# An adaLN layer of RWKV and FP4 SwiGLU: tiles turned by a DMA as two 16-bit planes, joint block scales, and a joint time-mix sum

## The chip, the cores and the metric

One core of one Trainium2 chip runs the whole program. The metric is the device time of one execution in microseconds (us). A core has five engines with their own instruction streams: TensorE (PE, with its weight loads as PEld), VectorE (DVE), ScalarE (ACT), GpSimd (POOL) and SyncE (SP, which here issues nearly all DMAs). They meet only at semaphores.

## The reference, cut to what matters

`x` is 8 sequences of 1024 rows of 512 numbers (f32). Every row goes through an attention-like half and a gated feed-forward half, each behind a layer norm whose result is scaled and shifted by numbers that depend on the sequence.

```python
mod = (_silu(c) @ wmod).reshape(8, 6, 1, -1);  sa, ca, ga, sb, cb, gb = ...
h = _layernorm(x) * (1 + ca) + sa
# attention half: token shift, three projections, a scan over time
shifted = pad(h)[:, :-1]
k, v, r = (mix(h, shifted) @ W.T for the key, value, receptance weights);  r = sigmoid(r)
out_t = (num + exp(first + k_t) * v_t) / (den + exp(first + k_t))
num, den = td * num + exp(k_t) * v_t, td * den + exp(k_t)
x = x + ga * ((r * out) @ Wo.T + bo)
# feed-forward half: inputs and weights rounded to FP4 in blocks of 16 numbers
h = _layernorm(x) * (1 + cb) + sb
x = x + gb * fp4_linear(silu(fp4_linear(h, w_gate)) * fp4_linear(h, w_up), w_down)   # 512 -> 1408 -> 512
```

The rounding takes each block's largest absolute value over 6 as its scale, divides by it, snaps to the grid 0, 0.5, 1, 1.5, 2, 3, 4, 6 and multiplies by the scale again.

## The kernel before

The 8192 rows are 64 tiles of 128 rows (P = 128). A step works on several tiles at different stages at once: in step g, tile g is in the feed-forward half, tile g+1 has its normalised row rounded to FP4, tile g+2 is projected by Wo and gets its second layer norm, tiles g+4 (in pairs, 256 time steps of half of the channels, `CH`) pass the time-mix scan, tile g+5 is mixed with its shifted self, and tile g+6 (`q` in the code) gets its first layer norm and is transposed. `each_step` writes steps -5 to 1 out, runs 7 turns of a hardware loop over 8 steps each (2 to 57), and writes steps 58 to 64 out. On every engine the work stands in the fixed order in which `step` writes it; waits on semaphores are placed by hand.

**First layer norm and turn.** `ln1_load` (SP) fetches a tile into `xa`; DVE takes its statistics, POOL the factors, `ln1_normal` (ACT, L272) normalises it in place. `ln1_transpose` (PE, L281) turns its four 128x128 blocks of f32 by a matmul with the identity into the PSUM bank `ps_t` (bank 7). `ln1_before` and `ln1_now` (ACT, through `ln1_share`, L304) read that bank 24 times with 128 columns each, and write the six scaled versions that the token shift needs.

**One step on PE**, in its order: gate and up products of tile g (`gate_and_up`, 96 matmuls of 352 columns in four quarters, L1288), the Wo projection of g+2 (12 of 512, L1304), the three projections of the pair (72 of 256, L1288), the four transposes of g+6 (L281), the down products of g (`down`, 33 of 512, L1407: 15 in part 0, 18 in part 1).

**Rounding.** `quantise` (DVE) works in eight numbered instructions: 1 the maximum of each block (L362), 2 and 3 the inverse scale (a TENSOR_SCALAR, L364, and a RECIPROCAL, L366, on as many columns as there are blocks, in `ps_t`), 4 the product (L368), 5 and 6 the snap with a square that ACT has made (L370, L372), 7 and 8 the f16 high and low part (L377). It runs for the first half of the hidden row (`q0`, 704 numbers, 44 blocks), for the second (`q1`), and for the normalised row of tile g+1 (`qx`, 512 numbers, 32 blocks; its parts land in `hxl`). POOL makes the scales by `scale_parts`, three instructions for each of the three (L387, L389, L391). SP turns the f16 parts by DMA transposes: `h2l` into `h2T` in two parts for the down products (L833, two DMAs a part), `hxl` into `xT` for the next gate products (L838).

**Time mix.** `wkv_product`, `wkv_scan` (four scans of 256 columns, L1257) and `wkv_quotient` (DVE): four instructions of 256 columns (L1266) add the bonus term to `num` and `den`, for both halves `u` of the channels; then a reciprocal (L1269) and two products (L1271, L1274).

**Buffers and waits around the change.** `ps_t` holds both the turned tile and the inverse scales, so DVE's rounding waits for `hT_s` (ACT has read the turned tile), and PE's transposes wait for `hq_v` and `xq_v` (the scales have been used). `fin` (f32, 512 columns) takes `gb` times the down product (DVE, L1112), POOL adds it to `x2` (L932, `fin_p`), and SP stores it (L851).

## Time and profile before

| what | value |
|---|---|
| time, median of 3 runs | 2257.21 us (2256.62 to 2258.28) |
| the profiled execution | 2257.55 us, span of its records 2255.7 us |
| PE busy | 2143.6 us (95%) |
| PEld busy | 1398.7 us (62%) |
| DVE busy | 2078.7 us (92%) |
| ACT busy | 1335.4 us (59%) |
| POOL busy | 1256.5 us (56%) |
| share of the 16 DMA engines' span, SP's queue | 25.7% |
| granted TensorE clock, mean | 0.977 (0.9 or more in all but the first slices of the span) |

Busy time is the union of an engine's instructions; the ends of pipelined matmuls are modelled, so neighbouring matmuls overlap in the rows, and the time that one costs is the distance from start to start. The chain of waits follows the work that ended last back to the beginning, and names at each step what released it.

### The profile page before, as it was taken

Reading aid. Unit: us, or ns where it says so; the run is one execution under the profiler, and the core shown is the slowest. Engines: PE = TensorE matmul, PEld = TensorE weight load, DVE = VectorE, ACT = ScalarE, POOL = GpSimd, SP = SyncE. Lnnn points to the kernel's source line nnn. Section 1 sums busy time; section 2 is a strip of 40 time slices with the busy share of each in tenths; the row PEclk is TensorE's granted clock in tenths of the full one; section 3 lists DMA queues with packets and bytes.
Section 4 is the critical chain, followed back from the end, with each engine's and each line's share of the span. In section 5 each row is a group of like instructions: output and inputs, shape, how many; then the busy total and the mean of one; then the engine's idle time right before and its main releaser. Section 6 shows DMA issues by size and latency. Waiting matters only on the chain.

```text
span 2255.7 us, 51037 instructions
## 1 busy us (share of the span) xinstructions
PE 2143.6 (95%) x14272; PEld 1398.7 (62%) x14272; DVE 2078.7 (92%) x3238; ACT 1335.4 (59%) x2800; POOL 1256.5 (56%) x1805
## 2 busy tenths in 40 slices
PE   5548999999999999999999999999999999999997
PEld 2235666666666666666666666666666666666654
DVE  8889999999999999999999999999999999999885
ACT  5866665666566656665666566566656665666311
POOL 5535555655665566555555655565556556655431
PEclk8669999999999999999999999999999999999999
DMA  7311222222222222321232222322322222222222
GB/s 245 101 52 30 54 64 56 71 59 66 50 71 63 65 48 53 80 69 45 53 83 64 50 53 64 82 49 55 64 56 71 58 66 50 71 63 60 45 57 47
DMA packets 302456, 146.89 MB, mean 65 GB/s; under 512 B 266928, under 2 KB 266928, under 8 KB 301112
## 3 DMA queue, kind: packets, MB, share of 16 engines
q1 hardware_dynamic: 295200, 143.01, 25.7%
q8 instruction: 127, 2.08, 0.4%
q10 hardware_dynamic: 6944, 0.29, 0.2%
q14 instruction: 185, 1.52, 0.2%
HBM read 63.47 MB, written 16.86 MB: 36 GB/s over the span
## 4 chain that ended last, share of the span: by engine, by line
PE 82%; DVE 9%; issue 4%; POOL 1%; ACT 1%; DMA 1%; DVEq 0%; SPq 0%; POOLq 0%
PE bank L1288 56%; PE bank L1407 18%; PE bank L1304 6%; PE bank L281 1%; DVE amax L362 1%; DVE tq L370 1%; POOL h2l L570 1%; PE bank L752 1%; DMA h2T<-h2l 1%; DVE h L1232 0%; DVE nq L372 0%; DVE bank L366 0%; DVE h2l L377 0%; DMA tab<-in_L_ffn_w_up_dram 0%; ACT bank L382 0%
## 5 line engine op out<-in xcount | busy, mean ns | idle before, releaser
L1288 PE MATMUL bank<-w_gu,xT 128*128 128x352 f16 x5952 | 901.0, 313 | 10.6 <-DMA xT<-hxl 7.7
L1288 PEld LDWEIGHTS bank<-w_gu,xT 128*128 128x128 f16 x5952 | 582.5, 98 | 327.9 <-DMA xT<-hxl 7.9
L1288 PE MATMUL bank<-mixed,w_pr 128*128 128x256 f16 x4608 | 516.0, 273 | 0.0
L1288 PEld LDWEIGHTS bank<-mixed,w_pr 128*128 128x128 f16 x4608 | 452.3, 98 | 66.4
L1407 PE MATMUL bank<-w_dn,h2T 128*128 128x512 f16 x2112 | 469.2, 380 | 6.3 <-DMA h2T<-h2l 6.0
L1407 PEld LDWEIGHTS bank<-w_dn,h2T 128*128 128x128 f16 x2112 | 206.4, 98 | 244.8 <-DMA h2T<-h2l 10.1
L304 ACT ACTIVATE before<-bank,a_before 128x128 f32<-128x128 f32 x768 | 275.1, 481 | 19.0 <-ACT before L297 12.8
L978 ACT ACTIVATE sg<-bank 128x352 f32<-128x352 f32 x256 | 118.1, 462 | 275.7 <-PE bank L1288 274.8
L432 POOL TENSOR_SCALAR st<-st 128x1 f32<-128x1 f32 x128 | 120.8, 944 | 286.6 <-DVE st L428 283.1
L304 ACT ACTIVATE mixed<-bank,a_now 128x128 f32<-128x128 f32 x768 | 278.6, 552 | 0.0
L382 ACT ACTIVATE sq<-h 128x704 bf16<-128x704 f32 x128 | 100.8, 787 | 295.5 <-DVE h L368 295.4
L876 POOL TENSOR_TENSOR mixed<-mixed 128x512 f16<-128x512 f32 x192 | 217.4, 1161 | 4.5 <-ACT mixed L971 4.5
L1269 DVE RECIPROCAL ek<-ek 128x512 f32<-128x512 f32 x64 | 214.6, 3353 | 2.2
L1304 PE MATMUL bank<-w_pr,rw 128*128 128x512 f16 x768 | 178.2, 382 | 8.7 <-POOL rw L910 8.7
L910 POOL TENSOR_TENSOR rw<-th,rw 128x512 f16<-128x512 f32 x64 | 78.7, 1230 | 153.3 <-ACT rw L998 153.3
L1232 DVE SCALAR_TENSOR_TENSOR h<-bank,sg 128x352 f32<-128x352 f32 x256 | 131.9, 516 | 19.1 <-ACT sg L978 16.8
L946 POOL COPY carry<-num 128x2 f32<-128x2 f32 x64 | 19.0, 297 | 225.8 <-DVE den L1257 225.8
L1049 ACT ACTIVATE th<-bank 128x512 f32<-128x512 f32 x64 | 38.5, 601 | 177.1 <-PE bank L1288 177.1
L391 POOL TENSOR_TENSOR slo<-sneg,shi 128x44 f16<-128x44 f32 (+1 forms) x192 | 125.5, 653 | 27.4 <-POOL shi L389 21.8
L1304 PEld LDWEIGHTS bank<-w_pr,rw 128*128 128x128 f16 x768 | 75.5, 98 | 92.3 <-issue 11.6
L370 DVE SCALAR_TENSOR_TENSOR tq<-sq,h 128x704 f32<-128x704 bf16 x128 | 114.0, 890 | 17.5 <-ACT sq L382 17.5
L971 ACT CAST mixed<-mixed 128x512 f16<-128x512 f32 x192 | 106.3, 618 | 36.2 <-DVE mixed L1238 36.2
(117 smaller groups left out, 3126.0 us busy)
## 6 DMA issues: line engine op xcount, KB each, us to landing
xa<-in_L_attn_x_dram SPq DMA_DIRECT2D x64, 256.0 KB, 2.7
x<-in_L_attn_x_dram SPq DMA_DIRECT2D x64, 256.0 KB, 2.8
out_dram<-x SPq DMA_DIRECT2D x64, 256.0 KB, 2.0
tab<-mod_dram SPq DMA_DIRECT2D x8, 1024.0 KB, 4.7
w_dn<-in_L_wmod_dram SPq DMA_DIRECT2D x4, 1024.0 KB, 7.4
h2T<-h2l SPq DMA_TRANSPOSE x256, 2.8
tab<-in_L_ffn_w_gate_dram SPq DMA_DIRECT2D x11, 256.0 KB, 3.4
tab<-in_L_ffn_w_up_dram SPq DMA_DIRECT2D x11, 256.0 KB, 4.0
```

The lines of the kernel that those rows point to most:

```text
L304: nc.scalar.activation(dst[:, m, k, :], ps_t[:, k * P:(k + 1) * P], ACT.Identity, scale=table[:, m, 0, k, at_seq(seq)], bias=table[:, m, 1 ...
L370: ins = nc.vector.scalar_tensor_tensor(tmp, sq[:, 0:n], C0, src, ALU.add, ALU.add)
L391: nc.gpsimd.tensor_tensor(l_, n_, h_, ALU.subtract).then_inc(s, 1)
L432: nc.gpsimd.tensor_scalar(st[:, 8:9], st[:, 7:8], EPS, None, ALU.add).then_inc(s, 1)
L876: nc.gpsimd.tensor_tensor(kin[:, m, 1, :, at:at + P], now[:, m], kin[:, m, 0, :, at:at + P], ALU.subtract).then_inc(kinl_p, 1)
L971: nc.scalar.copy(kin[:, m, 0, :, at:at + P], now[:, m]).then_inc(kinh_s, 1)
L978: nc.scalar.activation(sg[:, i % 2, :], bank[2 * (i % 2)][:, 0:PIECE], ACT.Silu, scale=1.0 / (SQ * SW)).then_inc(sg_s, 1)
L1232: nc.vector.scalar_tensor_tensor(h2[:, half, at:at + PIECE], bank[2 * (i % 2) + 1][:, 0:PIECE], 1.0 / (SQ * SW), sg[:, i % 2, :], ALU.mult ...
L1269: nc.vector.reciprocal(ek[:, :, :], ek[:, :, :]).then_inc(wkv_v, 1)
L1288: last = nc.tensor.matmul(out, left[k][a], right[k][b], start=(k == 0 and i == 0), stop=(k == n - 1 and i == 2))
L1304: last = nc.tensor.matmul(ps_o[:, :], rw[:, cp, a, k, at:at + P], w_pr[:, 3, b, k, :], start=(k == 0 and i == 0), stop=(k == KC - 1 and i ...
L1407: last = nc.tensor.matmul(ps_o[:, :], h2T[:, a, k, :], w_dn[:, b, k, :], start=(k == 0 and i == 0), stop=(k == IC - 1 and i == 2))
```

## The change

Three edits, all in the steady steps.

1. **Tiles 6 to 63 are turned by a DMA instead of by PE** (`by_planes`; tiles 0 to 5 stay as they were). A DMA transpose moves 16-bit elements, so ACT first splits the normalised f32 tile into its low and its high 16 bits (`ln1_split`: one copy of 128x1024 u16 with stride 2 from `xa` into `row16`, behind the fourth silu of the step). SP turns the two planes by one DMA transpose of eight 128x128 blocks into `fin16` (`ln1_planes`, behind the store of the finished tile and ahead of part 1 of `h2T`). ACT joins them back into `xa` (`ln1_join`, between the Exp and the Tanh of the time mix). `ln1_share` then reads the turned tile from `xa` instead of PSUM. `row16` is the buffer that was `hxl` and `fin16` the one that was `fin`, so DVE's last two rounding instructions of the row wait for `split_in`, and its `fin` instruction waits for the join (`ln1_t`). PE's transposes and their waits go. DVE's waits for `hT_s` ahead of its block scales go with them.
2. **One inverse scale for half and row.** DVE takes the maxima of the first half and of the row one after the other, and then makes both inverse scales by one TENSOR_SCALAR and one RECIPROCAL of 76 columns (`inverse_both`) instead of two of each (44 and 32 columns). Its `gated(g, 2)` moves ahead of instructions 5 and 6 of the first half. POOL makes both sets of scales in three instructions instead of six.
3. **One bonus instruction for both sums.** `num` and `den`, and the terms that are added to them, now lie side by side (`sums`, `terms`), so that `wkv_quotient` has two instructions of 512 columns instead of four of 256.

```diff
+PLANES = 6
...
+        terms = sb("terms", [P, 2, 2, CH], F32)
+        ekv, ek = terms[:, :, 0, :], terms[:, :, 1, :]
+        sums = sb("sums", [P, 2, 2, CH + 1], F32)
+        num, den = sums[:, :, 0, :], sums[:, :, 1, :]
+        row16 = sb("row16", [P, 2, H], U16)
+        hxl = row16[:, :, :].bitcast(F16)
+        fin16 = sb("fin16", [P, 2 * H], U16)
+        fin = fin16[:, :].bitcast(F32)
+        planes = row16[:, :, :]
+        planes_T = fin16[:, :].rearrange("p (a n) -> p a n", a=2)
...
         def ln1_load(sp, n):
             if past(later(n, -2)):
-                sp.wait_ge(ln1_t, nth(sp, ln1_t, later(n, -2)))
+                if by_planes(later(n, -2)):
+                    sp.wait_ge(hT_s, nth(sp, hT_s, later(n, -2)))
+                else:
+                    sp.wait_ge(ln1_t, nth(sp, ln1_t, later(n, -2)))
...
+        def by_planes(n):
+            return not isinstance(n[0], int) or n[1] >= PLANES
+        def halves(v):
+            return v.bitcast(U16).rearrange("p (n a) -> p a n", a=2)
+        def ln1_split(act, n):
+            act.wait_ge(ln1_s, nth(act, ln1_s, n))
+            act.wait_ge(xt_in, nth(act, xt_in, later(n, -6)))
+            nc.scalar.copy(planes, halves(xa[:, n[1] % 2, :])).then_inc(split_s, 1)
+        def ln1_planes(sp, n):
+            sp.wait_ge(split_s, nth(sp, split_s, plane(n)))
+            sp.dma_start_transpose(planes_T.rearrange("p a (k n) -> p (a k) n", n=P),
+                                   planes.rearrange("p a n -> p (a n)")).then_inc(split_in, 16)
+        def ln1_join(act, n):
+            act.wait_ge(split_in, nth(act, split_in, plane(n)))
+            nc.scalar.copy(halves(xa[:, n[1] % 2, :]), planes_T).then_inc(ln1_t, 1)
+        def tile_T(n):
+            return xa[:, n[1] % 2, :] if by_planes(n) else ps_t[:, :]
...
                         sp.dma_start(tile_of(ot, o), x2[:, o[1] % 4, :]).then_inc(stored[o[1] % 4], 16)
+                    if runs(q) and by_planes(q):
+                        ln1_planes(sp, q)
                     transposes(1, 5, IC)
...
+                        if runs(n):
+                            pool.wait_ge(xq_v, nth(pool, xq_v, n, 1))
+                        scale_parts(pool, NBH + NB if runs(n) else NBH, 1, SQ, hq_p, lambda k: count(hq_p, g, k))
...
                         silu(g, 3)
+                        if runs(q) and by_planes(q):
+                            ln1_split(act, q)
                         square_half(g, 1)
...
                         nc.scalar.activation(ek[:, :, :], both(ps_k), ACT.Exp, scale=1.0 / (SX * SW)).then_inc(exp_s, 1)
+                    if runs(q) and by_planes(q):
+                        ln1_join(act, q)
...
+                    def inverse_both():
+                        dve.wait_ge(hq_v, nth(dve, hq_v, g, 1))
+                        dve.wait_ge(xq_v, nth(dve, xq_v, n, 1))
+                        blocks = slice(NBH, 2 * NBH + NB)
+                        nc.vector.tensor_scalar(ps_t[:, blocks], amax_w[:, blocks], TIE / 6.0, TINY, ALU.mult, ALU.max).then_inc(hq_v, 1)
+                        dve.wait_ge(hq_v, nth(dve, hq_v, g, 2))
+                        nc.vector.reciprocal(ps_t[:, blocks], ps_t[:, blocks]).then_inc(hq_v, 1)
...
                         if past(later(n, -1)):
                             dve.wait_ge(xt_in, nth(dve, xt_in, later(n, -1)))
+                        if runs(q) and by_planes(q):
+                            dve.wait_ge(split_in, nth(dve, split_in, plane(q)))
                         qx(7)
...
+                        if runs(n5) and by_planes(n5):
+                            dve.wait_ge(ln1_t, nth(dve, ln1_t, n5))
                         nc.vector.scalar_tensor_tensor(fin[:, :], ps_o[:, :], 1.0 / (SQ * SW), tab[:, 4, :],
...
+                    for u in range(2):
+                        dve.wait_ge(wkv_v, nth(dve, wkv_v, p, 4 + u))
+                        nc.vector.scalar_tensor_tensor(terms[:, u, :, :], terms[:, u, :, :], bonus[:, oc + u:oc + u + 1],
+                                                       sums[:, u, :, 0:CH], ALU.mult, ALU.add).then_inc(wkv_v, 1)
...
-                    if runs(q) and j >= -1:
+                    if runs(q) and j >= -1 and not by_planes(q):
                         transpose_tile()
```

DVE, the rounding of the first half and of the row in step 1, between the second and the third `gated` (L1232 before, L1322 now). Before:

```order
L1232 SCALAR_TENSOR_TENSOR h<-bank,sg 128x352 [waits sg_s,gu_t]
L362 TENSOR_REDUCE amax<-h 128x44 [waits h2_v,hT_s]
L364 TENSOR_SCALAR bank<-amax 128x44 [waits hq_v]
L366 RECIPROCAL bank<-bank 128x44 [waits hq_v]
L368 TENSOR_TENSOR h<-h,bank 128x704 [waits hq_v]
L362 TENSOR_REDUCE amax<-hx 128x32 [waits hT_s,aff_p]
L364 TENSOR_SCALAR bank<-amax 128x32 [waits xq_v]
L366 RECIPROCAL bank<-bank 128x32 [waits xq_v]
L368 TENSOR_TENSOR hx<-hx,bank 128x512 [waits xq_v]
L370 SCALAR_TENSOR_TENSOR tq<-sq,h 128x704 [waits hq_s]
L372 SCALAR_TENSOR_TENSOR nq<-sq,tq 128x704 [waits hq_v]
L1232 SCALAR_TENSOR_TENSOR h<-bank,sg 128x352 [waits sg_s,gu_t]
```

DVE at the same place now:

```order
L1322 SCALAR_TENSOR_TENSOR h<-bank,sg 128x352 [waits sg_s,gu_t]
L408 TENSOR_REDUCE amax<-h 128x44 [waits h2_v]
L408 TENSOR_REDUCE amax<-hx 128x32 [waits aff_p]
L1166 TENSOR_SCALAR bank<-amax 128x76 [waits xq_v,hq_v]
L1168 RECIPROCAL bank<-bank 128x76 [waits hq_v]
L414 TENSOR_TENSOR h<-h,bank 128x704 [waits hq_v]
L1173 TENSOR_TENSOR hx<-hx,bank 128x512 [waits hq_v]
L1322 SCALAR_TENSOR_TENSOR h<-bank,sg 128x352 [waits sg_s,gu_t]
L416 SCALAR_TENSOR_TENSOR tq<-sq,h 128x704 [waits hq_s]
L418 SCALAR_TENSOR_TENSOR nq<-sq,tq 128x704 [waits hq_v]
L423 TENSOR_TENSOR h2l<-nq,shi 128x704 [waits hq_v,hq_p,ht_in1,ht_in0]
```

Two of the four small instructions are gone, and the third `gated` no longer stands between instruction 6 (L418) and instruction 7 (L423) of the first half.

SP, its queue in step 1, from the first part of `h2T` to the turn of the row (`hxl` before is `row` now). Before:

```order
L833 DMA_TRANSPOSE h2T<-h2l 128x5x128 [waits hq_v,dn_t]
L833 DMA_TRANSPOSE h2T<-h2l 128x5x128 [waits hq_v]
L851 DMA out_dram<-x 128x512 [waits fin_p]
L833 DMA_TRANSPOSE h2T<-h2l 128x6x128 [waits hq_v] x2
L838 DMA_TRANSPOSE xT<-hxl 128x8x128 [waits xq_v,gu_t]
```

SP at the same place now:

```order
L879 DMA_TRANSPOSE h2T<-h2l 128x5x128 [waits hq_v,dn_t]
L879 DMA_TRANSPOSE h2T<-h2l 128x5x128 [waits hq_v]
L897 DMA out_dram<-x 128x512 [waits fin_p]
L310 DMA_TRANSPOSE fin<-row 128x8x128 [waits split_s]
L879 DMA_TRANSPOSE h2T<-h2l 128x6x128 [waits hq_v] x2
L884 DMA_TRANSPOSE xT<-row 128x8x128 [waits xq_v,gu_t]
```

The turn of the planes stands between the store and the second part of `h2T`, in the same queue.

ACT in step 1, from the fourth silu (L978 before, L1030 now) to the first read of the turned tile. Before:

```order
L978 ACTIVATE sg<-bank 128x352 [waits h2_v,gu_t]
L382 ACTIVATE sq<-h 128x704 [waits hq_v]
L1041 ACT_TABLE_LOAD [waits kvr_t]
L1041 ACTIVATE ek<-bank 128x512 [waits wkv_v]
L1049 ACTIVATE th<-bank 128x512 [waits kvr_t,rwl_p]
L297 COPY before<-before 128x12 [waits hT_s,mix_v]
L304 ACTIVATE before<-bank,a_before 128x128 [waits ln1_t,hT_s]
```

ACT at the same place now:

```order
L1030 ACTIVATE sg<-bank 128x352 [waits h2_v,gu_t]
L306 COPY row<-xa 128x1024 [waits xt_in,ln1_s]
L428 ACTIVATE sq<-h 128x704 [waits hq_v]
L1095 ACT_TABLE_LOAD [waits kvr_t]
L1095 ACTIVATE terms<-bank 128x2x256 [waits wkv_v]
L315 COPY xa<-fin 128x2x512 [waits split_in]
L1105 ACTIVATE th<-bank 128x512 [waits kvr_t,rwl_p]
L343 COPY before<-before 128x12 [waits hT_s,mix_v]
L350 ACTIVATE before<-xa,a_before 128x128 [waits ln1_t,hT_s]
```

The split (L306) stands ahead of the square of the second half, the join (L315) ahead of the Tanh.

## Rows read from the trace of the kernel before

**Rows 1.** The page: busy us of the engines, share of the span, instructions.
```profile
PE 2143.6 (95%) x14272; PEld 1398.7 (62%) x14272; DVE 2078.7 (92%) x3238; ACT 1335.4 (59%) x2800; POOL 1256.5 (56%) x1805
```

**Rows 2.** Pieces of the chain of waits: start us, us, what; three steps.
```profile
1006.12 7.12 PE bank L1407 x33
...
1038.45 7.12 PE bank L1407 x33
...
2076.78 7.12 PE bank L1407 x33
...
2108.67 7.12 PE bank L1407 x33
```

**Rows 3.** Groups by line, PE, whole span: busy us, mean ns | idle before.
```profile
L1288 PE MATMUL bank<-w_gu,xT 128*128 128x352 f16 x5952 | 901.0, 313 | 10.6 <-DMA xT<-hxl 7.7 <-issue 2.1 <-DVE h L1232 0.7
...
L281 PE MATMUL bank<-id,xa 128*128 128x128 f32 x256 | 40.4, 283 | 36.2 <-ACT xa L272 28.3 <-issue 7.9
```

**Rows 4.** Timeline of DVE, the same instruction in two neighbouring steps.
```profile
1072.00 0.18 DVE L428 BATCH_NORM_AGGREGATE st<-st 128x2 f32<-128x6 f32 x1
...
1103.85 0.18 DVE L428 BATCH_NORM_AGGREGATE st<-st 128x2 f32<-128x6 f32 x1
```

**Rows 5.** Groups of DVE by line and form, 600 to 1600 us.
```profile
L366 DVE RECIPROCAL bank<-bank 128x44 f32<-128x44 f32 x62 | 27.4, 441 | 2.1
...
L364 DVE TENSOR_SCALAR bank<-amax 128x44 f32<-128x44 f32 x62 | 12.8, 207 | 2.2
L366 DVE RECIPROCAL bank<-bank 128x32 f32<-128x32 f32 x31 | 11.4, 366 | 1.1
```

**Rows 6.** Timeline of DVE, the bonus instructions and what follows.
```profile
1043.02 0.85 DVE L1266 SCALAR_TENSOR_TENSOR ekv<-ekv,bonus,num 128x256 f32<-128x256 f32 x2
...
1044.70 3.35 DVE L1269 RECIPROCAL ek<-ek 128x512 f32<-128x512 f32 x1
1047.97 0.63 DVE L1271 SCALAR_TENSOR_TENSOR th<-th,ekv 128x512 f32<-128x512 f32 x1
```

**Rows 7.** Timeline of POOL in the step after, slo of the first half.
```profile
1061.70 0.82 POOL L391 TENSOR_TENSOR slo<-sneg,shi 128x44 f16<-128x44 f32 x1 [0.15 <-POOL shi L389]
```

**Rows 8.** Timeline of ACT, one step; in brackets the idle time before.
```profile
1005.72 0.60 ACT L1049 ACTIVATE th<-bank 128x512 f32<-128x512 f32 x1 [3.25 <-PE bank L1288]
...
1017.20 0.46 ACT L978 ACTIVATE sg<-bank 128x352 f32<-128x352 f32 x1
...
1032.10 0.79 ACT L382 ACTIVATE sq<-h 128x704 bf16<-128x704 f32 x1 [3.96 <-DVE h L368]
```

**Rows 9.** Groups of ACT by line: a long 16-bit copy, and reads from PSUM and SBUF.
```profile
L382 ACT ACTIVATE sqx<-hx 128x512 bf16<-128x512 f32 x64 | 40.3, 630 | 20.6 <-DVE hx L368 16.3
...
L1041 ACT ACTIVATE ek<-bank 128x512 f32<-128x512 f32 x64 | 38.4, 600 | 0.7
...
L1070 ACT COPY w_dn<-bank 128x1024 f16<-128x1024 f16 (+1 forms) x12 | 10.9, 1068 | 0.0
```

**Rows 10.** Timeline of SP's queue around the store; the page's landings from issue.
```profile
1032.24 0.36 SPq L851 DMA_DIRECT2D out_dram<-x  x1
1035.47 2.60 SPq L833 DMA_TRANSPOSE h2T<-h2l  x2
...
h2T<-h2l SPq DMA_TRANSPOSE x256, 2.8
...
xT<-hxl SPq DMA_TRANSPOSE x62, 3.1
```

**Rows 11.** The turn of the hardware loop: DVE's timeline, then the chain a step later.
```profile
1052.03 0.69 DVE L1112 SCALAR_TENSOR_TENSOR fin<-bank,tab 128x512 f32<-128x512 f32 x1 [2.71 <-issue]
...
1103.35 3.84 DMA h2T<-h2l
```

**Rows 12.** Timeline of DVE near the end, the last row that is rounded.
```profile
2205.32 0.69 DVE L1112 SCALAR_TENSOR_TENSOR fin<-bank,tab 128x512 f32<-128x512 f32 x1 [0.65 <-PE bank L1407]
...
2207.27 0.69 DVE L368 TENSOR_TENSOR hx<-hx,bank 128x512 f32<-128x512 f32 x1
```

More of the change, by code:

```diff
@@ new lines, in row_scaled, with row_ready @@
+                    def row_scaled():
+                        if runs(g):
+                            dve.wait_ge(hq_p, nth(dve, hq_p, g, 3))
+                        else:
+                            dve.wait_ge(xq_p, nth(dve, xq_p, n))
+                    def row_ready():
+                        dve.wait_ge(aff_p, nth(dve, aff_p, n))
+                        if runs(n5) and not by_planes(n5):
+                            dve.wait_ge(hT_s, nth(dve, hT_s, n5))
+                    def inverse_both():
[5 more added lines that the diff above has]
+                        nc.vector.reciprocal(ps_t[:, blocks], ps_t[:, blocks]).then_inc(hq_v, 1)
@@ L1129, in step @@
                         gated(g, 1)
-                        if runs(n5):
+                        if runs(n5) and not by_planes(n5):
                             dve.wait_ge(hT_s, nth(dve, hT_s, n5))
                         dve.wait_ge(h2_v, nth(dve, h2_v, g, 2))
-                        for k in range(1, 5):
-                            q0(k)
+                        q0(1)
+                        if runs(n):
+                            row_ready()
+                            qx(1)
+                            inverse_both()
+                        else:
+                            q0(2)
+                            q0(3)
+                        q0(4)
                     if runs(o) and ends(o):
                         finish(o)
-                    if runs(n):
-                        dve.wait_ge(aff_p, nth(dve, aff_p, n))
-                        if runs(n5):
-                            dve.wait_ge(hT_s, nth(dve, hT_s, n5))
+                    if runs(n) and runs(g):
+                        scale_row()
+                    elif runs(n):
+                        row_ready()
                         for k in range(1, 5):
@@ L1147, in step @@
                     if runs(g):
+                        gated(g, 2)
                         dve.wait_ge(hq_s, nth(dve, hq_s, g, 1))
[L1149 to L1150 removed]
                         q0(5)
                         q0(6)
[L1153 to L1154 removed]
                         if past(later(g, -1)):
```

67 lines of the change are left out of this document (30 added, 37 removed).

## The prediction

> **What bounds the kernel now.** I read the page first. PE is busy for 95% of the span and DVE for 92% [rows 1], so two engines may be the bound, and neither share says which. Next I read the chain of waits through the steady steps. It runs along PE without a gap: a step's down products begin at 1006.12 us, the next step's at 1038.45, 32.33 us later [rows 2]. The same view near the end, where the last tile has been transposed and the rest of a step is unchanged, has 2076.78 to 2108.67, 31.89 us [rows 2]. So the kernel before contains its own experiment: a step without transposes is 0.44 us shorter. Last I read DVE's own pace. Just behind a turn of the hardware loop DVE is late, waits for nobody and repeats itself every 31.85 us [rows 4]. It has only 0.48 us of air in a PE step of 32.33, and would have none in one of 31.89. Edit 1 speeds PE up; edits 2 and 3 have to keep DVE out of the way.
>
> **Edit 1, what goes.** 58 of the 64 tiles (6 to 63) are no longer turned by PE, all in steps 0 to 57 where PE is the chain. 58 x 0.44 = 25.5 us [rows 2]. I take the step's difference for the four transposes' price. By the group's mean, one transpose lasts 283 ns [rows 3]. That is from its start to its end, while its neighbours overlap it; the step's length pays 0.11 us each. TensorE: Matmul & The Clock Gate of the Trainium skill (Part 4: PE-mode transpose) gives about 275 ns for a transpose in one kernel's context, and the trace agrees with it as a duration. Taken as a price, four would cost 1.1 us a tile and 58 tiles 64 us; the two steps of rows 2 contradict it.
>
> **Edit 1, what comes.** Four things, none on PE.
> - The split on ACT, 128x1024 in 16 bits. The nearest row is the 1024-column f16 copy at 1.07 us [rows 9]; with a stride of 2 I allow up to 1.6. It stands where ACT idles for 3.96 us ahead of the square [rows 8]. Cost 0.
> - The turn of the planes. SP reaches it behind the store, whose issue ends at 1032.60 [rows 10]. It is the same form as the turn of the row (eight blocks), which lands 3.1 us after its issue [rows 10]: 1035.7. Its issue occupies SP for about 1.2 us, until 1033.9, and part 1 of `h2T` is issued from 1035.47 [rows 10]. So 1.5 us lie between them in SP's queue.
> - The join on ACT, again 1.07 to 1.6 us, from 1035.8 to 1036.9 or 1037.4. ACT idles for 3.25 us ahead of the Tanh, which comes 0.40 us before the down products (1005.72 against 1006.12), here at 1038.05 [rows 2, 8]. It fits with 0.7 to 1.2 us to spare. Behind it on ACT are the Tanh, all 24 reads of the tile and the next step's first silu, which DVE's first `gated` awaits.
> - The 24 reads of the tile come from SBUF instead of PSUM. With 512 columns the read from SBUF lasts 630 ns and the one from PSUM 600 [rows 9], so 0 to 24 x 0.03 = 0.7 us a step; I take 0.4. They lie in ACT's stretch from the Tanh to the end of the first silu, 1005.72 to 1017.66, 11.94 us [rows 8]. It begins 0.40 us before the down products, which take 7.12 [rows 2], so now the silu ends 4.4 us into the gate products. These take 96 x 901.0/5952 = 14.5 us [rows 3], and PE needs DVE's first `gated` only for their third quarter, 7.2 us in. For `gated`, 352 columns, I allow the 0.63 of a 512-column instruction [rows 6]. The air is 2.2 us; without the transposes the stretch begins 0.44 us later against PE, which leaves 1.8, less 0.4 for the reads: 1.4. Cost 0. VectorE: DVE Perf Modes of the Trainium skill (SBUF-src ops pay a fixed extra latency per instruction) puts ScalarE at 224 cycles from SBUF against 172 from PSUM, at 1.2 GHz 43 ns an instruction; by that page the reads cost 1.0 us, still inside that air.
>
> **The coupling back to PE** is part 1 of `h2T`. Its two issues take 2.60 us from 1035.47, the second starts near 1036.9 and lands 2.8 us later at 1039.7 [rows 10]. PE wants it behind 15 of the 33 down products, at 1038.45 + 15/33 x 7.12 = 1041.7 [rows 2]. The air is 2.0 us in a usual step; a step behind the turn of the loop it is zero (the chain goes through this DMA, 3.84 us from 1103.35) [rows 11]. Now PE comes 0.44 us earlier: 1.6 us is left, if DVE keeps its place against the gate products.
>
> **Edits 2 and 3: DVE.** Inverse scales: before 0.207 + 0.441 for 44 columns and 0.2 + 0.366 for 32 [rows 5], with some 0.03 us between instructions 1.34 us. RECIPROCAL gains 75 ns over 12 columns, so 76 columns cost 0.441 + 32 x 0.00625 = 0.64, the TENSOR_SCALAR 0.24; with gaps 0.93. Gain 0.41. The third `gated` no longer covers the end of instruction 6, whose result 7 needs: a loss of 0.1 to 0.2. Bonus: four instructions take from 1043.02 to 1044.70, 1.68 us; one over 512 columns takes 0.63 and is followed closely [rows 6], two are 1.32. Gain 0.36. Sum 0.6 us a step: DVE's own pace goes from 31.85 to 31.25, 0.64 us of air under 31.89. Against this, POOL makes the scales of 76 columns before instruction 7 may start, where it had to finish only 44. Its slo takes 0.82 us [rows 7]; if it grows with the columns it is 0.6 us later, if its time is overhead 0. I take 0.3: DVE at 31.5, still under PE. So edits 2 and 3 are worth nothing in the steady steps by themselves, except as cover for edit 1.
>
> **Ends.** Three bonus pairs stand on the chain while the pipeline fills: 3 x 0.36, I take 1.0 us. In the last steps DVE waits for the end of the down products, then does `fin` and all four scale instructions of the row, from 2205.32 to the product at 2207.27, 1.95 us [rows 12]; now only `fin` (0.6 from start to start) stands before it: 1.3 us less on the path of the last rounded row, and 0.4 for an earlier one that waits in the same way: 1.7.
>
> **Turns of the loop.** DVE loses 2.7 us at each of the seven [rows 11] and this stays. The join can then come late for a step, as SP's store comes later too. I add 1.5 us in all for it; between -3 (DVE catches up faster) and +8.
>
> **Sum**, against the profiled execution of 2257.55 us (span 2255.7; it is 0.3 above the median of the runs): 2257.55 - 25.5 - 1.0 - 1.7 + 1.5 = 2230.9, say **2231 us**.
>
> **Rivals.**
> - *DVE, POOL or ACT share the bound.* For: DVE has 0.4 us of air by my sum, and POOL's scales, a loss behind instruction 6 and ACT's reads are all bounded, not known. With slo at its upper bound and the loss at 0.2, DVE stands at 31.9, PE's own figure; another 0.2 us makes a step of 32.1: 2231 + 58 x 0.2 = 2243. Range 2238 to 2254. Against: the gains of 0.41 and 0.36 rest on rows. Chance 0.17.
> - *Slower: the planes' DMA in front of part 1 of `h2T`.* One queue, in order. If the planes are issued right before part 1 or are moved with it, part 1 lands up to 3.1 us later [rows 10]; 1.6 of it is air, 1.5 is PE's wait, a step is 33.4 and the kernel 58 x 1.1 = 64 us slower, 2321. It is slower than before from 2.0 us of delay on. For: the DMA is put ahead of the coupling that is tight. Against: 1.5 us between the two issues. Chance 0.06.
> - *No change.* PE's 0.44 us turns into a wait elsewhere in every step, because DVE was the true pace: 2255 or so. Against: DVE's 31.85 and PE's 31.89 are both below 32.33. Chance 0.04.
> - *A transpose costs PE its whole duration*: 58 x 4 x 0.283 = 66 us by rows 3, 2191. Rows 2 speak against it. Chance 0.01. (The same price is what the PE-mode transpose section of the Trainium skill's TensorE page would lead to.)
> - *More than forecast.* DVE's greater air ends the waits behind the loop's turns as well, 5 to 8 us more: 2224. Chance 0.03.
> - *Forecast*, PE alone sets the steady step: 2226 to 2238. Chance 0.69.
>
> The range that leaves out no more than 2 in 10: 2224 to 2246. A difference under 0.2% (4.5 us) can't be told from no change by a measurement of this kernel. Faster: 0.69 + 0.01 + 0.03 and nearly all of the 0.17, 0.89. Same: 0.04 and 0.01 of the first rival, 0.05. Slower: 0.06.
>
> **What the profile after would show.** Steps of 31.9 us between the starts of the down products, no transposes in the loop, and PE still busy to 99% there. DVE waiting a little at the `gated` instructions for ACT or PE in usual steps. Split and join of 1.1 to 1.6 us, each in an ACT gap, the Tanh where PE releases it. The planes landing some 3 us after issue, and part 1 of `h2T` before PE wants it. One RECIPROCAL of 76 columns at 0.64 us, bonus instructions at 0.64. I am wrong if steps are longer than 32.1, if PE's matmuls of L1407 wait for `h2T` in every step, or if the Tanh waits for the join.

## The result, and the profile after

| | before | after |
|---|---|---|
| median of the runs | 2257.21 us (2256.18 to 2258.28) | 2268.80 us (2264.94 to 2269.56) |
| profiled execution | 2257.55 us | 2268.80 us, span 2267.0 us |
| first down products, step 0 to 57 | 228.72 to 2076.61 us | 227.87 to 2087.51 us |
| mean step between them (57) | 32.419 us | 32.625 us |

The ratio is 1.0044, 95% interval 1.0032 to 1.0055: the change makes the kernel 11.6 us (0.4%) slower, and 2231 was forecast. The 57 steps hold all of it: 57 x (32.625 - 32.419) = 11.7 us; between the two traces the filling pipeline gives 0.85 back and the tail costs 0.4.

The page of the kernel after (busy time; the chain that ended last; the two groups of TensorE that wait):

```profile
PE 2126.6 (94%) x14040; PEld 1371.1 (60%) x14040; DVE 2046.7 (90%) x2984; ACT 1500.0 (66%) x2916; POOL 1238.1 (55%) x1616
...
PE 24%; DVE 19%; ACT 18%; issue 15%; POOL 12%; DMA 7%; ACTq 3%; SPq 1%; DVEq 1%; POOLq 1%
...
L1378 PE MATMUL bank<-w_gu,xT 128*128 128x352 f16 x5952 | 903.9, 313 | 27.1 <-DMA xT<-row 14.0
...
L1497 PE MATMUL bank<-w_dn,h2T 128*128 128x512 f16 x2112 | 473.9, 381 | 18.6 <-DMA h2T<-h2l 18.6
```

PE and DVE are both less busy than in rows 1, as intended, and yet it takes longer. The second line is the finding. In the kernel before, the same line of the page reads:

```profile
PE 82%; DVE 9%; issue 4%; POOL 1%; ACT 1%; DMA 1%; DVEq 0%; SPq 0%; POOLq 0%
```

PE held 82% of the chain; now it holds 24%, and the rest is spread over all engines and the DMA. No engine is the bound, a sequence of waits is.

That PE's saving is real is seen in the same trace: 22 of the 57 steps last 31.89 or 31.90 us, the figure of rows 2. The others last 32.1 to 34.2, in a pattern that repeats with the eight steps of a turn of the hardware loop. So I measure the damage as the time over 31.89 in eight steps: 8 x (32.625 - 31.89) = 5.9 us a turn. (Before it is 0.7 over steps of 32.33.)

**Who waits for the planes.** The buffer `fin` in the trace of after (instructions that write or read it, min/median/max in ns):

```profile
L310 SPq DMA_TRANSPOSE fin<-row x58: 1276/1292/2212, 221.8 to 2083.5; - x58
L315 ACT COPY xa<-fin x58: 1334/1342/1354, 225.3 to 2086.7; 128x1024 uint16<-128x1024 uint16 x58
...
  ACT xa L315: 76.1, 57
...
DMA to landing us min/median/max: 3.0/3.1/4.6
```

The join (L315) waits for the transfer in 57 of 58 tiles, 76.1 us in all. ACT's list of waits in the same trace:

```profile
ACT xa L315 <- DMA fin<-row: 76.1, 57, 2.6
...
ACT th L1105 <- PE bank L1378: 10.8, 7, 3.4
```

Before, the Tanh waited for PE in 61 of 64 steps (3.25 us at 1005.72 [rows 8]); now it does so in 7. The transfer, not TensorE, releases it.

**The circle.** The chain of waits of after in steady steps, in order of time (start, length, what):

```profile
1888.32 0.36 SPq L897
1888.86 3.04 DMA fin<-row
...
1899.83 3.92 ACT mixed L350 x10
...
1905.46 0.47 ACT sg L1030
...
1907.30 2.06 DVE mixed L1328
...
1909.90 1.14 ACT mixed L1023 x2
...
1911.67 2.29 POOL mixed L925 x2
...
1915.29 0.87 POOL slo L437
...
1916.62 0.52 DVE h2l L423
...
1918.80 1.31 POOL x L984
1920.33 0.36 SPq L897
1920.88 3.25 DMA fin<-row
```

Read it as a ring: transfer of the planes, join, Tanh, 24 reads of the tile, silu, DVE's mixing, ACT's casts, POOL's lower parts (L925), POOL's scales, DVE's `h2l`, POOL's bias addition (L949), POOL's add of `fin` (L984), SP's store, and the next tile's transfer. The chain's view names other instructions between `h2l` and L984; on POOL's own timeline L949 stands there, waits for `h2l` and ends as L984 begins:

```profile
1917.57 1.27 POOL L949 TENSOR_TENSOR x<-x,tab 128x512 f32<-128x512 f32 x1 [1.42 <-DVE h2l L423]
```

There is no PE in the ring. From 1888.86 to 1920.88 it takes 32.02 us, 0.13 more than PE's step of 31.89. What DVE loses at a turn of the loop (`DVE fin L1198 <- issue: 15.7, 6, 2.8`: 15.7 us in 6 turns, 2.6 each) can't be made good in a ring without air: ACT's next Tanh is late, so are DVE and POOL, so is the following transfer, and PE waits again several steps on, for `h2T`, for `xT` and for DVE's first `gated`.

The same ring from the Tanh on (ACT's timeline of after):

```profile
1893.14 0.58 ACT L1105 ACTIVATE th<-bank 128x512 f32<-128x512 f32 x1
...
1894.07 4.72 ACT L350 ACTIVATE before<-xa,a_before 128x128 f32<-128x128 f32 x12 [0.26 <-ACT before L343]
...
1899.45 4.70 ACT L350 ACTIVATE mixed<-xa,a_now 128x128 f32<-128x128 f32 x12
...
1924.15 1.34 ACT L315 COPY xa<-fin 128x1024 uint16<-128x1024 uint16 x1 [1.28 <-DMA fin<-row]
1925.36 0.58 ACT L1105 ACTIVATE th<-bank 128x512 f32<-128x512 f32 x1
```

Tanh to store is 1920.33 - 1893.14 = 27.19 us, store to Tanh 5.03 (0.55 to the transfer, 3.25 until it lands, 1.21 of the join, and the gap): 32.22 this time round.

**What makes the ring longer than 32.0.** The loss is 0.735 us a step over 31.89, 41.9 us in 57 steps, and a ring of 32.0 with 2.6 at each of six turns explains about half. The timelines of SP and ACT in after give the parts. From the Tanh to the next transfer's issue are 27.7 us in most steps and 29.9 in the six with a turn: some 13 us. The ring at its shortest is 3.06 + 1.21 + 27.72 = 31.99, so 0.10 a step: 6 us. And from a transfer's issue to the join are 3.06 us at best, but 3.34 in the mean of 58, which sums to 16 us, the largest piece. Some 7 us are left, in smaller waits. The long landings stand at the same steps of each turn, two to four steps behind it:

```profile
1986.00 4.47 DMA fin<-row
```

The store of 256 KB, issued 0.55 us ahead of the transfer, lengthens with it: at 1888 us the two land in 2.2 and 3.0 us, at 1985 in 3.9 and 4.5. In e6 (below), where the transfer is issued 4 to 5 us ahead of the store, all 58 land in 3.2 to 3.4 us. What lengthens the two together isn't shown; single stores take up to 4.3 us in the kernel before as well.

### The profile page after: what moved, and what is told of

The parts are those of the page before. It is cut to its first block, busy times and chain, and to the rows that moved or that the text cites. A ratio compares the mean times of both kernels' runs of the same rounds, so it can differ in the third digit from the quotient of the medians.

```text
span 2267.0 us, 50042 instructions
## 1 busy us (share of the span) xinstructions
PE 2126.6 (94%) x14040; PEld 1371.1 (60%) x14040; DVE 2046.7 (90%) x2984; ACT 1500.0 (66%) x2916; POOL 1238.1 (55%) x1616
## 4 chain that ended last, share of the span: by engine, by line
PE 24%; DVE 19%; ACT 18%; issue 15%; POOL 12%; DMA 7%; ACTq 3%; SPq 1%; DVEq 1%; POOLq 1%
PE bank L1378 18%; ACT mixed L350 7%; POOL mixed L925 5%; DMA fin<-row 4%; DVE mixed L1328 4%; PE bank L1497 4%; ACT before L350 3%; ACT mixed L1023 2%; DVE amax L408 2%; ACTq L350 2%; PE bank L1394 2%; DVE h2l L423 2%; POOL slo L437 2%; POOL x L984 1%; DVE st L276 1%
## 5 line engine op out<-in xcount | busy, mean ns | idle before, releaser
L1378 PEld LDWEIGHTS bank<-w_gu,xT 128*128 128x128 f16 x5952 | 580.6, 98 | 350.1 <-DVE h L1322 19.5
L350 ACT ACTIVATE before<-xa,a_before 128x128 f32<-128x128 f32 x696 | 274.0, 480 | 14.4 <-ACT before L343 12.6
L350 ACT ACTIVATE mixed<-xa,a_now 128x128 f32<-128x128 f32 x696 | 273.0, 481 | 0.0
L925 POOL TENSOR_TENSOR mixed<-mixed 128x512 f16<-128x512 f32 x192 | 217.7, 1162 | 4.0 <-ACT mixed L1023 4.0
L1359 DVE RECIPROCAL terms<-terms 128x512 f32<-128x512 f32 x64 | 214.6, 3353 | 2.2
L998 POOL COPY carry<-sums 128x2 f32<-128x2 f32 x128 | 78.5, 643 | 225.8 <-DVE sums L1347 225.8
L1030 ACT ACTIVATE sg<-bank 128x352 f32<-128x352 f32 x256 | 117.1, 458 | 108.4 <-PE bank L1378 107.1
L1322 DVE SCALAR_TENSOR_TENSOR h<-bank,sg 128x352 f32<-128x352 f32 x256 | 132.3, 518 | 49.7 <-ACT sg L1030 49.6
L1347 DVE TENSOR_TENSOR_SCAN sums<-decay,sums,terms 128x256 f32<-128x256 f32 x256 | 171.4, 732 | 2.4
L949 POOL TENSOR_TENSOR x<-x,tab 128x512 f32<-128x512 f32 x64 | 81.4, 1272 | 103.6 <-DVE h2l L423 103.6
L1394 PEld LDWEIGHTS bank<-w_pr,rw 128*128 128x128 f16 x768 | 75.5, 99 | 92.1 <-issue 11.4
```

The lines of the kernel that those rows point to most:

```text
L350: nc.scalar.activation(dst[:, m, k, :], tile_T(n)[:, k * P:(k + 1) * P], ACT.Identity, scale=table[:, m, 0, k, at_seq(seq)], bias=table[:, ...
L925: nc.gpsimd.tensor_tensor(kin[:, m, 1, :, at:at + P], now[:, m], kin[:, m, 0, :, at:at + P], ALU.subtract).then_inc(kinl_p, 1)
L1030: nc.scalar.activation(sg[:, i % 2, :], bank[2 * (i % 2)][:, 0:PIECE], ACT.Silu, scale=1.0 / (SQ * SW)).then_inc(sg_s, 1)
L1322: nc.vector.scalar_tensor_tensor(h2[:, half, at:at + PIECE], bank[2 * (i % 2) + 1][:, 0:PIECE], 1.0 / (SQ * SW), sg[:, i % 2, :], ALU.mult ...
L1347: nc.vector.tensor_tensor_scan(s[:, u, 1:CH + 1], decay[:, oc + u:oc + u + 1].to_broadcast([P, CH]), e[:, u, :], s[:, u, 0:1], ALU.mult, A ...
L1359: nc.vector.reciprocal(ek[:, :, :], ek[:, :, :]).then_inc(wkv_v, 1)
```

## The experiments

Theory 1: the loss is this ring (the *circle* below), and a second path that shares its first half: PE's projections, Tanh, the 24 reads, silu, DVE, ACT, POOL, DVE, part 1 of `h2T`, PE's down products (the *PE path* below). Theory 2: the planes' transfer contends with the other DMAs. Theory 3: ACT's added work alone. All times are medians, all ratios to runs of the kernel before on the same chip. Over 31.89 is worked out from the starts of the down products as above (over 32.33 where PE still transposes: e2 and e7). The steps are read from one profiled execution of each kernel; that of e4 is its slowest, 2257.8 us.

| kernel | median us | ratio, 95% interval | mean step | over, per 8 steps |
|---|---|---|---|---|
| after | 2268.8 | 1.0044 (1.0032 to 1.0055) | 32.625 | 5.9 |
| e1, `fin` added first | 2307.3 | 1.0222 (1.0205 to 1.0239) | 33.275 | 11.1 |
| e2, edits 2 and 3 only | 2260.4 | 1.0011 (1.0001 to 1.0020) | 32.426 | 0.8 |
| e3, edit 1 only | 2284.5 | 1.0111 (1.0096 to 1.0127) | 32.909 | 8.2 |
| e4, short join | 2253.3 | 0.9982 (0.9972 to 0.9991) | 32.352 | 3.7 |
| e5, reads from PSUM | 2240.4 | 0.9928 (0.9911 to 0.9944) | 32.093 | 1.6 |
| e6, early planes | 2249.3 | 0.9954 (0.9940 to 0.9968) | 32.260 | 3.0 |
| e9, e6 and reads from PSUM | 2238.4 | 0.9915 (0.9900 to 0.9930) | 32.060 | 1.4 |
| e7, transfer beside PE's transposes | 2257.2 | 0.9995 (0.9986 to 1.0005) | 32.397 | 0.5 |
| e10, e6 and scales apart | 2246.3 | 0.9947 (0.9934 to 0.9961) | 32.161 | 2.2 |
| e11, e6 and short join | 2248.5 | 0.9962 (0.9946 to 0.9977) | 32.208 | 2.5 |

**e1: POOL adds `fin` ahead of the biased row.**

```diff
+                    if runs(o):
+                        pool.wait_ge(fin_v, nth(pool, fin_v, o))
+                        nc.gpsimd.tensor_tensor(x2[:, o[1] % 4, :], fin[:, :], x2[:, o[1] % 4, :], ALU.add).then_inc(fin_p, 1)
                     if runs(n2) and runs(g):
                         pool.wait_ge(hq_v, nth(pool, hq_v, g, 8))
                         biased_row()
-                    if runs(o):
...
```

> The changed kernel with one pair swapped on GpSimd: the addition that finishes tile g-1 (L984) goes ahead of the bias addition (L949), so that it needn't wait for the first half's eighth rounding instruction. Theory 1, a loop that does not pass PE: in the changed kernel the planes' DMA of one step waits for the store, the store for L984, L984 for L949, that for DVE's rounding, that for GpSimd's scales and low inputs, these for DVE's mix, that for ACT's 24 reads, and these for the join of the step before: 1888.86 to 1920.88 us, 32.02 us from one planes' DMA to the next, more than PE's 31.89, with no slack for the 2.6 us that DVE loses at each turn of the hardware loop. The swap takes 1.4 us of waiting and 1.27 of L949 out of it: 29.4 us, PE sets the step, 2230 to 2238 us. Theory 2, the added DMA transpose crowds the queue ahead of part 1 of h2T and of the row: 58 of them are still issued, so about 2265 stays, or it gets worse as they move. Theory 3, ACT's added work alone: ACT's work is unchanged, so 2260 or more.

Measured 2307.3 us, 38.5 above the kernel after and far from theory 1's 2230 to 2238. A new cost came with the swap (timeline of e1, POOL and DVE in one stretch):

```profile
985.21 1.27 POOL L980 TENSOR_TENSOR x<-fin,x 128x512 f32<-128x512 f32 x1
985.28 1.58 DVE L423 TENSOR_TENSOR h2l<-nq,shi 128x704 f16<-128x704 f16 x1 [0.22 <-POOL slo L437]
986.79 0.51 DVE L423 TENSOR_TENSOR h2l<-nq,slo 128x704 f16<-128x704 f16 x1
```

POOL's add now starts together with DVE's `h2l`, which lasts 1.58 us beside it, in 58 of 128 instances, and 0.52 otherwise. That is 1.06 us a step on DVE, which has no air, and on the PE path. And the way to the transfer hardly became shorter. SP's timeline in the same stretch:

```profile
986.94 2.58 SPq L879 DMA_TRANSPOSE h2T<-h2l  x2
989.86 0.36 SPq L897 DMA_DIRECT2D out_dram<-x  x1
```

POOL's add ends at 986.48, but the store stands in SP's queue behind part 0 of `h2T`, which waits for `h2l` and ends its issues at 989.52. In the kernel after part 0's issues end at 1919.36 and the store begins at 1920.33, so at most some 0.6 us could be won there, not the 2.7 that was expected. This run doesn't tell the theories apart; it tells that an order of POOL's work can't be moved as if it were free for DVE, and that the ring has a second branch through SP's queue.

**e2: edits 2 and 3 only**: `by_planes` returns False, so PE transposes every tile.

> Edits 2 and 3 alone: all tiles are turned by PE, DVE and GpSimd have the joint scales and the joint bonus instructions. All theories: PE's step stays 32.33 us, so only the ends gain, 1 to 3 us, and some of the waits at the loop's turns: 2253 to 2257 us. If instead the reordered rounding on DVE and GpSimd (wait for the 76-column scales, the third gated moved) is what costs, this kernel is slower than before as well, over 2260.

Measured 2260.4, 3.1 us (0.1%) above the kernel before and outside the 2253 to 2257 that was expected, at the edge of the alternative's "over 2260". The steps don't bear that alternative out: they are 32.33 as before, and of the 2.6 us between the two traces 1.4 lie ahead of the first down products, 0.4 in the 57 steps and 0.8 in the tail. DVE's greater air changes nothing while PE is the chain, as the prediction said of the steady steps; the gain at the ends isn't there.

**e4 and e5: each takes a piece out of the circle.** e4 joins 16 columns of each plane and leaves out the rest (0.23 us instead of 1.34); e5 makes the 24 reads from PSUM, with other data.

```diff
-            nc.scalar.copy(halves(xa[:, n[1] % 2, :]), planes_T).then_inc(ln1_t, 1)
+            nc.scalar.copy(halves(xa[:, n[1] % 2, :])[:, :, 0:16], planes_T[:, :, 0:16]).then_inc(ln1_t, 1)
```

```diff
-                nc.scalar.activation(dst[:, m, k, :], tile_T(n)[:, k * P:(k + 1) * P], ACT.Identity,
+                nc.scalar.activation(dst[:, m, k, :], ps_t[:, 2 * P:3 * P] if by_planes(n) else ps_t[:, k * P:(k + 1) * P], ACT.Identity,
```

> The changed kernel with a join of 16 columns of each plane instead of 512, so what the reads of the turned tile see is not the turned tile; its waits and the DMA stay. Theory 1: some 1.1 us of the 1.34 us leave the loop of 32.02, it is 30.9, below PE's 31.89 by 1.0 a step, 8 over a turn of the hardware loop, more than the 2.6 lost there: 2230 to 2238. Theory 2, the DMA queue: the same DMAs at nearly the same places, so 2260 or more.

> The changed kernel, but ACT's 24 reads of a DMA-turned tile take 128 columns of a PSUM bank that hold something else, so the mixed inputs are not the tile's; split, DMA, join and all waits stay. The 24 reads go from 9.43 us a step back to about 8.64. Theory 1: 0.8 us leaves the loop, 31.2, below PE by 0.7 a step: 2231 to 2242, a little above the kernel with the short join. Theory 2: unchanged, 2260 or more. If the SBUF reads were the whole cause, this one is the fastest of the four.

Measured 2253.3 (missed: 2230 to 2238 was expected) and 2240.4 (within 2231 to 2242, but below e4 and not above it). The join is 1.11 us shorter and gives 15.5 us; the reads are only 0.8 us a step shorter (4.29 and 4.34 us for twelve, below, instead of 4.72 and 4.70) and give 28.4. The smaller cut gives the greater gain, so it isn't the amount of ACT's work that counts. Theory 1 reads it thus: the join lies on the circle alone, the reads on the circle and on the PE path. ACT's timeline of e5:

```profile
999.93 0.60 ACT L1105 ACTIVATE th<-bank 128x512 f32<-128x512 f32 x1 [0.54 <-PE bank L1378]
...
1000.89 4.29 ACT L350 ACTIVATE before<-bank,a_before 128x128 f32<-128x128 f32 x12 [0.26 <-ACT before L343]
...
1005.76 4.34 ACT L350 ACTIVATE mixed<-bank,a_now 128x128 f32<-128x128 f32 x12
```

The Tanh waits for PE again, though the whole join and the transfer at its old place are in this kernel. With 0.8 us of air the circle recovers from a turn of the loop. e4 has 1.1 us of air in the circle and still 3.7 us over in eight steps, near e6's 3.0: what is left there is the PE path.

**e6: the circle cut.** The planes land in a buffer of their own, the transfer is issued as soon as the tile is split, and DVE's `fin` doesn't wait for the join.

```diff
+        planes16 = sb("planes16", [P, 2 * H], U16)
...
-        planes_T = fin16[:, :].rearrange("p (a n) -> p a n", a=2)
+        planes_T = planes16[:, :].rearrange("p (a n) -> p a n", a=2)
...
+                    if runs(q) and by_planes(q):
+                        ln1_planes(sp, q)
                     transposes(0, 0, 5)
...
-                    if runs(q) and by_planes(q):
-                        ln1_planes(sp, q)
                     transposes(1, 5, IC)
...
-                        if runs(n5) and by_planes(n5):
-                            dve.wait_ge(ln1_t, nth(dve, ln1_t, n5))
```

> The planes go through a buffer of their own (2 KB in each partition), so their transfer starts when ACT has split the tile, ahead of part 0 of h2T in SP's queue, and waits neither for VectorE's product fin to be added nor for the store behind that add. All else is the changed kernel's: 12+12 reads from SBUF, the join of 1.34 us, edits 2 and 3. Theory 1 (the loss is a circle that passes ScalarE, VectorE, GpSimd and SP once in each step and not TensorE, 32.02 us long against 31.89, which has nothing left for VectorE's 2.6 us at each turn of the hardware loop): the circle is cut at the transfer, Tanh waits for TensorE again, and what stays is the longer way from Tanh to part 1 of h2T; mean step 32.15 to 32.4 instead of 32.625, 2240 to 2256 us. Theory 2 (the transfer contends with the other DMAs, wherever it is issued): it now runs beside the two parts of h2T instead of ahead of part 1, their landings stretch, 2265 or more. Theory 3 (ScalarE's added 2.4 us and slower reads alone are the loss): nothing changes by more than 3 us, 2266 to 2271.

Measured 2249.3 us: 19.5 below the kernel after, 9.1 below the kernel before. ACT still splits, joins and reads from SBUF as long as in the kernel after, and the 58 transfers still run; only what they wait for has changed. That excludes theory 3 as the whole cause, and theory 2 for the transfer at its new place, away from the store. SP's and ACT's timelines of e6:

```profile
994.79 1.24 SPq L310 DMA_TRANSPOSE planes<-row  x1
996.21 2.58 SPq L879 DMA_TRANSPOSE h2T<-h2l  x2
...
1001.76 2.60 SPq L879 DMA_TRANSPOSE h2T<-h2l  x2
...
1000.98 1.33 ACT L315 COPY xa<-planes 128x1024 uint16<-128x1024 uint16 x1
1003.24 0.60 ACT L1104 ACTIVATE th<-bank 128x512 f32<-128x512 f32 x1 [0.93 <-PE bank L1375]
```

The transfer leaves 6.2 us before the join, which now waits for nobody, and the Tanh has 0.93 us of air against PE.

**e9: e6, and the reads from PSUM** (the edit of e5; other data).

> As the one before, and the 24 reads of a joined tile take PSUM (other data: columns of the bank that held the tile before), which leaves the tile's values out of the mixed rows. Theory 1: both parts of the loss are gone, the circle and the reads' 0.8 us a step; the turn of the hardware loop is again all that moves the step above 31.89: mean step 31.9 to 32.05, 2229 to 2237 us, where the reads from PSUM with the circle whole gave 32.093 and 2240.4. Theory 2: as the one before, 2250 or more. Theory 3: equal to the reads from PSUM alone, 2240.

Measured 2238.4, 1.4 us over theory 1's 2229 to 2237; its interval overlaps that of e5, so this run alone would fit theory 3's 2240 as well, which only e6 excludes. With the circle whole the cheap reads gave 28.4 us, with the circle cut 10.9: the rest of their effect was the circle's. And cutting the circle gives 19.5 with dear reads, and with cheap ones 2.0, which isn't clear of the noise. One cause with two handles: 0.8 us of air in the circle does nearly what cutting it does.

**e7: the transfer without anybody at its end.** PE transposes and ACT reads PSUM as in e2; split and transfer run at their places in the kernel after.

```diff
-            return xa[:, n[1] % 2, :] if by_planes(n) else ps_t[:, :]
+            return ps_t[:, :]
...
-                    if runs(q) and by_planes(q):
-                        ln1_join(act, q)
...
-                            dve.wait_ge(ln1_t, nth(dve, ln1_t, n5))
+                            dve.wait_ge(split_in, nth(dve, split_in, plane(n5)))
...
-                    if runs(q) and j >= -1 and not by_planes(q):
+                    if runs(q) and j >= -1:
```

> TensorE transposes every tile, as before, and ScalarE reads PSUM; but the split and the transfer of the planes run at their places in the changed kernel too, and VectorE's fin waits for the transfer's landing before it takes the buffer. Left out: the join; nobody reads the planes. It has edits 2 and 3. Theory 1: the transfer without anybody at its end costs what the split of 1.03 us adds to ScalarE and no more: within 4 us of edits 2 and 3 alone (2260.4), 2257 to 2265. Theory 2 (contention of the transfer with h2T's, the tile's and the weights' DMAs): most of the 8.4 us between edits 2 and 3 alone (2260.4) and the changed kernel (2268.8) comes with it, and above that TensorE's transposes are still paid: 2268 or more. Theory 3: ScalarE has 1.03 of the 3.2 us that it gained; 2261 to 2265.

Measured 2257.2, 3.2 us below e2, within theory 1's 2257 to 2265. Its transfers land in 3.0/3.1/4.8 us, as in the kernel after. So the half of theory 2 that says the transfer slows the others falls: it costs them nothing that shows. The other half stays: the transfer itself lands late at some steps, here where nobody waits for it, and in the kernel after on the circle, where it makes some 16 us of the loss.

**e3: edit 1 only**, with DVE's and POOL's code of before.

> Edit 1 alone: the tile goes through the planes; VectorE's and GpSimd's code is that of before (four bonus instructions, the scales of half and row apart, gated 2 behind q0(5)). Theory 1: VectorE's place hangs on ScalarE's Tanh, and what edits 2 and 3 give VectorE in front of the split and of part 1 of h2T is missing in the circle; the mean step is 0.1 to 0.6 us longer than the changed kernel's: 2275 to 2305 us. Theory 2: edits 2 and 3 don't touch the queue; as the changed kernel or up to 4 us off, 2265 to 2273. Theory 3: the same.

Measured 2284.5, 15.7 above the kernel after (theory 1's 2275 to 2305), where edits 2 and 3 alone are worth nothing (e2). They are worth something only where DVE lies on a path that sets the end. The chain of e3 shows it, DVE 35% of it:

```profile
DVE 35%; issue 24%; PE 17%; ACT 10%; DMA 5%; POOL 3%; DVEq 2%; ACTq 1%; SPq 1%; POOLq 0%
```

**e10 and e11: what is left in e6.** e10 gives POOL's scales back in two times three instructions, the half's first; e11 has e4's short join.

```diff
                         pool.wait_ge(hq_v, nth(pool, hq_v, g, 1))
-                        if runs(n):
-                            pool.wait_ge(xq_v, nth(pool, xq_v, n, 1))
-                        scale_parts(pool, NBH + NB if runs(n) else NBH, 1, SQ, hq_p, lambda k: count(hq_p, g, k))
-                    elif runs(n):
+                        scale_parts(pool, NBH, 1, SQ, hq_p, lambda k: count(hq_p, g, k))
+                    if runs(n):
```

> The kernel with early planes (2249.3 us), and GpSimd forms the scales of half and row in three instructions each again, the half's first; VectorE's inverse stays in one pair for both. In that kernel VectorE waits 16.2 us in 59 times ahead of h2l for GpSimd's slo of 76 columns, which lies on the way from Tanh to part 1 of h2T. Theory 1: that wait shrinks by 0.1 to 0.2 us a step, and what TensorE waits falls in the roughly 20 of 57 steps that are above 31.89: 0 to 4 us less, 2245 to 2250. If GpSimd's added three instructions (some 1.5 us a step, ahead of the biased row) matter instead: over 2251. The rival that the wait is hidden: 2249 within 1.5.

> The kernel with early planes, and the join copies 16 columns of each plane instead of 512 (left out: the rest of the tile's values). With the circle whole the short join gave 15.5 us (2268.8 to 2253.3). Theory 1: with the circle cut the join still lies ahead of no Tanh (Tanh waits for TensorE), but behind it: Tanh starts when TensorE's product ends, unless the join of 1.34 us is in the way; so the shorter join gives less than with the circle whole, 0 to 6 us: 2243 to 2250. If the join is as dear as before the circle was cut (15 us), the circle wasn't what made it dear: 2233 to 2237.

Measured 2246.3 and 2248.5, both as theory 1 had them. The short join gave 15.5 us with the circle whole and 0.8 with it cut, less than the spread of the runs: the join was dear only as a part of the circle. e10 is 3.0 us below e6, and its interval overlaps that of e6, so the gain is likely and not shown. The wait that it was to shorten did shrink; DVE's waits for POOL's scales fell, e6 ahead of e10:

```profile
DVE h2l L423 <- POOL slo L437: 16.2, 59, 0.6
```

```profile
DVE h2l L423 <- POOL slo L437: 10.9, 66, 0.3
```

Apart from the two with other data for the reads (e5, e9), e10 has the lowest median, 12 us (0.5%) under the kernel before. What PE still waits for in the steady steps of e6 (240 to 2060 us) is `h2T`, 7.4 us in 11 times, DVE's `gated`, 6.0 in 6, and `xT`, 2.4 in 5. The longest steps follow each turn of the loop, and no run took the turns away.

## Why the prediction was wrong

**PE's saving (right).** Steps of 31.89 us are there, 22 of 57, as rows 2 promised: 57 x 0.44 = 25.1 us. What went wrong is the term for the turns of the loop, +1.5 us, between -3 and +8. The time over PE's step rose from 5.1 us in the 57 steps (57 x 0.089) to 57 x 0.735 = 41.9, so the term was +36.8. (The turns that cost DVE its 2.6 us are six, not seven: DVE's list of waits has 15.7 us in 6 times.) With this and 25.1, 0.85 and 0.4, the sum is 2257.55 - 25.1 + 36.8 - 0.85 + 0.4 = 2268.8, the measured figure.

**The step that failed: "It fits with 0.7 to 1.2 us to spare."** This air was measured in one step, with the store held at the time it had before. But the store itself hangs on the Tanh of the step before, by way of ACT, DVE and POOL. Whoever adds a wait that closes a ring must go round it once. The rows were there: Tanh 1005.72 [rows 8] to store 1032.24 [rows 10] is 26.52 us; the store's issue 0.36, the transfer 3.1, the join 1.07 to 1.6 and the 0.4 for the reads make it 31.5 to 32.0, against 31.89, before anything that edits 2 and 3 give. The air is -0.1 to +0.4 us, and DVE loses 2.7 at each turn. Measured were 32.02 and 32.22. To this comes what the rows before didn't show: the transfer behind the store lands in up to 4.6 us where 3.1 was taken.

**The PE path: "1.6 us is left".** The prediction subtracted the lost 0.44 us once, "if DVE keeps its place against the gate products". DVE's place hangs on the Tanh, and PE's transposes stood between the product that releases the Tanh and the down products. The path from the Tanh to part 1 of the next step's down products crosses two sets of transposes. Part 1's first issue came 2.81 us ahead of the down products before (1035.47 [rows 10]; the products' first row begins at 1038.28) and comes 1.28 ahead in e6 (1001.76 against 1003.04). The other kernels take the 1.53 us apart, by the same lead in their usual steps: 3.03 us in e2, so edits 2 and 3 give 0.2; 2.16 in e9, where PE's transposes are gone and the reads are cheap, so twice 0.44 is lost; and 1.28 in e6, so the dear reads take 0.88. The airs of `gated` (1.4) and of part 1 (1.6) were spent as two; they lie on one path, and each delay is taken from both. Of the 2.0 us some 0.5 were left.

**How much each was.** By the mean steps of the traces, 57 x (32.625 - 32.260) = 20.8 us of the 41.9 go with the circle, late landings included (after against e6), 57 x (32.260 - 32.060) = 11.4 with the reads on the PE path (e6 against e9), and 9.7 stay in e9, where 5.1 were there before.

**The reads (mis-sized).** Taken 0.4 us a step, measured 0.43 + 0.36 = 0.8 (e5 against after). The Trainium skill, VectorE: DVE Perf Modes (SBUF-src ops pay a fixed extra latency per instruction), gives ScalarE 52 cycles more from SBUF than from PSUM at 1.2 GHz, by which 43 ns an instruction and 1.0 us for the 24 is an estimate; the measured 0.8 is nearer to it than to the rows of 512 columns from which I took 0.4. In the prediction's sum neither 0.4 nor 0.8 costs anything; in the circle the 0.8 decides whether the Tanh waits for the transfer or for PE (e5).

**Split, join, transfer (right in size but for the late landings).** 1.03 and 1.34 us, within 1.07 to 1.6 but for the split's 0.04; the landing 3.1 us in the median and up to 4.6. The join waits, and the Tanh with it: the prediction named this as what would make it wrong.

**DVE (about right).** The joint inverse is 0.24 + 0.64 us, as forecast; two bonus instructions take 1.39 instead of 1.32. The joint scales make DVE wait 16.3 us in 59 steps for POOL, 0.28 a step, as taken (0.3), where the list of before has no such wait. But that this costs nothing is a matter of DVE's air, and the same 0.3 lies on the circle too.

**The ends (not shown, and wrong).** The fill is 0.85 shorter, 1.0 was forecast, but this isn't shown to be the edits': the first down products begin at 227.8 to 230.7 us in the twelve traces, at 227.84 in e3, which has neither edit 2 nor 3, and at 230.14 in e2, which has both. The tail's 1.7 didn't come. DVE takes the row's maxima earlier now, and waits there for POOL (`hx`, 0.9 us in two times), with the half's product and `fin` queued behind; that this is the reason isn't tested.

**The rivals.** None named the circle. The slower one had the same DMA, but priced it as a delay of part 1 in SP's queue; in e7 part 1 is issued 2.99 us ahead of the down products in usual steps, against 3.03 in e2 without the transfer.

## What to carry to other kernels

When a change adds a wait of an early stage for a late one, look for the ring that it closes across iterations, and add it up once round, with everything in it; an air read off one iteration is no air, since its ends move together. Several airs on one path are one air, and the smallest is all there is. Take a transfer on the ring at its longest, not at its median. And when two engines are near the bound, a loss that comes once in eight steps, as the turn of a hardware loop, sets how much air every ring needs, not the steady step.
